# A two-layer transformer kernel: wide forms of three small matmul groups in the mixer, another job order, and experts' choices added into two regions of DRAM

## The edit

Four things. `key_values_sum` multiplies whole 128-column blocks of k_exp by 132 columns of v_one instead of 32 by 33, and VectorE picks the diagonal blocks out of it. The parts of the maxima lie in one tile of 96 columns (48 of them used), so that one transpose per group takes the place of four; the copy is 128 columns wide, and three DMAs write the rows instead of four. The logits are computed transposed, with a zero-padded gate matrix of 32 columns as weights, then copied by ScalarE and transposed back. And a row's second choice is added into a second region of `src_dram`, cleared in the local attention stage; the load brings both regions, and VectorE adds them. The wait between the adds of two tiles is gone. Besides, the order of the jobs in `body` is another one on all five engines.

```diff
 def local_attention_block(...)
+                sp.dma_start(src_dram[bass.ds(b * S + T, S), :].rearrange("(p r) d -> p r d", p=P),
+                             no_rows.rearrange("p (r d) -> p r d", d=ROW)[:, 0:NT, 0:D]).then_inc(zero_filled, 16)
...
 def mixer_block(...)
-        max_part = sb("max_part", [P, NT, REP, 3], BF16)
-        maxT = sb("maxT", [3 * REP, 2, S], BF16)
+        max_part = sb("max_part", [P, 2 * NMP], BF16)
+        max_parts = max_part[:, 0:NMP].rearrange("p (j h t) -> p t h j", j=3, h=REP)
+        maxT = sb("maxT", [NMP, 2, P], BF16)
...
             def max_rows(b, g):
                 sp.wait_ge(maxT_ready, b * HKV + g + 1)
-                for h in range(REP):
-                    sp.dma_start(q_stack[K_SCORE:K_FULL, REP * g + h, :], maxT[3 * h:3 * h + 3, g % 2, :])\
-                        .then_inc(max_in[g], 16)
+                for j in range(3):
+                    sp.dma_start(q_stack[K_SCORE + j:K_SCORE + j + 1, REP * g:REP * (g + 1), :]
+                                 .rearrange("j h (t n) -> j (h t) n", t=NT),
+                                 maxT[REP * NT * j:REP * NT * (j + 1), g % 2, :]).then_inc(max_in[g], 16)
...
+            def copy_logits(b):
+                act.wait_ge(logits_done, b + 1)
+                act.activation(logitT[:, :], bank(m, RB)[:, 0:P], ACT.Copy).then_inc(logitT_ready, 1)
...
             def key_values_sum(b):
                 for c in range(C):
                     for t in range(NT):
-                        for j in range(P // HPAIR):
-                            g = c * (P // HPAIR) + j
-                            mm = pe.matmul(bank(m, LB)[HPAIR * j:HPAIR * (j + 1), c * (HPAIR + 1):(c + 1) * (HPAIR + 1)],
-                                           k_exp[:, t, HPAIR * g:HPAIR * (g + 1)], v_one[:, t, g, :],
-                                           start=(t == 0), stop=(t == NT - 1))
+                        mm = pe.matmul(bank(m, LB)[:, c * GRAM:(c + 1) * GRAM], k_exp[:, t, c * P:(c + 1) * P],
+                                       v_one[:, t, c * (P // HPAIR):(c + 1) * (P // HPAIR), :]
+                                       .rearrange("p g n -> p (g n)"), start=(t == 0), stop=(t == NT - 1))
...
             def transpose_max(b, g):
-                for t in range(NT):
-                    mm = pe.transpose(bank(m, IB).bitcast(BF16)[0:3 * REP, t * P:(t + 1) * P],
-                                      max_part[:, t, :, :].rearrange("p h j -> p (h j)"), m.ident_bf[:, :])
-                mm.then_inc(maxT_done, 1)
+                pe.transpose(bank(m, IB).bitcast(BF16)[0:2 * NMP, 0:P], max_part[:, :], m.ident_bf[:, :])\
+                    .then_inc(maxT_done, 1)
...
             def logits(b):
-                for t in range(NT):
-                    for c in range(C):
-                        mm = pe.matmul(bank(m, RB)[:, t * E:(t + 1) * E], srcT[:, c, t * P:(t + 1) * P],
-                                       gate_w[:, c, :], start=(c == 0), stop=(c == C - 1))
+                for c in range(C):
+                    for t in range(NT):
+                        mm = pe.matmul(bank(m, RB)[VW * t:VW * (t + 1), 0:P], gate_cols[:, c, :],
+                                       srcT[:, c, t * P:(t + 1) * P], start=(c == 0), stop=(c == C - 1))
                 mm.then_inc(logits_done, 1)
+
+            def transpose_logits(b):
+                pe.wait_ge(logitT_ready, b + 1)
+                pe.transpose(bank(m, RB)[:, P:2 * P], logitT[:, :], m.ident[:, :]).then_inc(logit_rows, 1)
...
 def experts_block(...)
-        src = sb("src_e", [P, 2, NT, D])
+        src = sb("src_e", [P, 2, TOPK, NT, D])
...
             def load_src(b):
-                sp.dma_start(src[:, b % 2, :, :], src_dram[b * S:(b + 1) * S, :].rearrange("(t p) d -> p t d", p=P))\
-                    .then_inc(src_in[b % 2], 16)
+                for k in range(TOPK):
+                    sp.dma_start(src[:, b % 2, k, :, :],
+                                 src_dram[k * T + b * S:k * T + (b + 1) * S, :].rearrange("(t p) d -> p t d", p=P))\
+                        .then_inc(src_in[b % 2], 16)
...
                 for t in range(RT):
-                    if t == 0 and i:
-
-                        pool.wait_ge(sent[(i - 1) % WB], 16 * RT * ((i - 1) // WB + 1))
-
...
-                dve.tensor_copy(place[:, u, :], xe[:, i % XB, :, D]).then_inc(place_ready, 1)
...
+                dve.scalar_tensor_tensor(out=place[:, u, :], in0=second[:, :], scalar=float(T), in1=xe[:, i % XB, :, D],
+                                         op0=ALU.mult, op1=ALU.add).then_inc(place_ready, 1)
...
             def stats(b):
+                for h in range(2):
+                    step(dve.tensor_tensor(pair(b, h), pair(b, h), src[:, b % 2, 1, 2 * h:2 * h + 2, :]
+                                           .rearrange("p t d -> p (t d)"), ALU.add))
+                step.settle()
```

More of the change, by code:

```diff
@@ L34 @@
 HPAIR = 2 * DH1
+GRAM = P // HPAIR * (HPAIR + 1)
 EPS_DEN = 1e-6
@@ L66 @@
 VW = 32
+NMP = 3 * REP * NT
 class Steps:
@@ L2114, in body @@
             def body(b, par, part):
+                if part(1):
+                    store_keys(b + 1)
                 if part(0):
@@ L2323, in body @@
                     normalise_first(b + 3)
+                if part(-2):
+                    scatter(b - 2, par, 3)
                 if part(2):
                     add_branch(b + 2, 0)
+                if part(-2):
+                    scatter(b - 2, par, 4)
+                    scatter(b - 2, par, 5)
+                if part(2):
                     add_branch(b + 2, 1)
+                if part(-2):
+                    scatter(b - 2, par, 6)
+                    scatter(b - 2, par, 7)
             for b in range(-3, -1):
@@ L2518, in body @@
                     exps(b, 0, 0)
+                    exps(b, 0, 1)
+                    exps(b, 0, 2)
+                    exps(b, 0, 3)
+                    exps(b, 1, 0)
+                if part(-1):
+                    copy_weighed(b - 1, 3)
                 if part(2):
                     modulate(b + 2, 0)
-                if part(0):
-                    exps(b, 0, 1)
-                if part(2):
                     modulate(b + 2, 1)
                 if part(0):
[L2526 to L2530, removed]
+                    exps(b, 1, 1)
                 if part(2):
@@ L2538, in body @@
                 if part(0):
[L2539 to L2540 removed]
                     exps(b, 2, 0)
[L2542 to L2551 removed]
+                    exps(b, 2, 1)
+                    copy_max(b, 1)
+                    exps(b, 2, 2)
+                    exps(b, 2, 3)
+                if part(1):
+                    modulate2(b + 1, 0)
+                if part(0):
                     exps(b, 3, 0)
[L2553 to L2554 removed]
+                if part(1):
+                    modulate2(b + 1, 1)
                 if part(0):
@@ L2569, in body @@
                 if part(1):
-                    first_part(b + 1, 0)
+                    second_part(b + 1, 0)
                 if part(0):
                     exps(b, 4, 3)
[L2573 to L2577, removed]
+                if part(-1):
+                    copy_o2T(b - 1, 0)
                 if part(2):
                     key_value_parts(b + 2, 0)
+                if part(0):
+                    exps(b, 5, 0)
+                    exps(b, 5, 1)
                 if part(1):
@@ L2591, in body @@
                 if part(0):
+                    exps(b, 6, 0)
+                if part(2):
+                    query_exp(b + 2, 1)
+                    query_exp(b + 2, 0)
+                if part(0):
                     exps(b, 6, 1)
                     copy_max(b, 2)
-                if part(1):
-                    second_part(b + 1, 1)
-                if part(0):
                     exps(b, 6, 2)
                     exps(b, 6, 3)
+                if part(2):
+                    key_value_parts(b + 2, 1)
+                if part(0):
                     exps(b, 7, 0)
@@ L2601, in body @@
                     exps(b, 7, 2)
+                    exps(b, 7, 3)
+                if part(-1):
+                    rms_seed(b - 1)
                 if part(2):
-                    key_value_parts(b + 2, 1)
+                    key_value_parts(b + 2, 2)
                 if part(0):
-                    exps(b, 7, 3)
                     exps(b, 8, 0)
+                if part(2):
+                    key_exp(b + 2, 0)
+                if part(0):
                     exps(b, 8, 1)
@@ L2643, in body @@
                     exps(b, 11, 3)
+                if part(1):
+                    first_part(b + 1, 2)
+                if part(0):
                     exps(b, 12, 0)
@@ L2649, in body @@
                     exps(b, 12, 2)
-                if part(1):
[L2651 to L2657, removed]
+                    exps(b, 12, 3)
+                if part(3):
+                    first_seed(b + 3)
+                if part(0):
+                    exps(b, 13, 0)
```

(222 more changed lines are left out.)

402 lines of the change are left out of this document (138 added, 264 removed).

## The computation

```python
# linear attention of layer 1 (16 heads of 16)
qf = jax.nn.elu(q) + 1.0
kf = jax.nn.elu(k) + 1.0
k_sum = jnp.sum(kf, axis=-2)
denom = jnp.sum(qf * k_sum[:, :, None, :], axis=-1, keepdims=True) + EPS
kv = jnp.einsum('bhsd,bhse->bhde', kf, v)
out = jnp.einsum('bhsd,bhde->bhse', qf, kv) / denom

# feed-forward branch of layer 1
src = _rmsnorm(x + _gqa(x, qw, qb, kw, kb, vw, vb, ow, ob), norm1_w)
src = src + _moe(src, gate_w, w1, w2)
return _rmsnorm(src, norm2_w)

# _moe, T = 8192 rows, 8 experts, TOP_K = 2
probs = jax.nn.sigmoid(x_flat @ gate_w)
_, sel = jax.lax.top_k(probs, TOP_K)
w_topk = jnp.take_along_axis(probs, sel, axis=1)
w_topk = w_topk / (jnp.sum(w_topk, axis=-1, keepdims=True) + 1e-06)
# rows are placed by expert up to its capacity, pass w1, gelu and w2,
out_w = out_rep * w_topk.reshape(-1)[:, None]
return out_w.reshape(T, TOP_K, D).sum(axis=1).reshape(B, S, D)
```

## The kernel as it stood

| what | value |
| --- | --- |
| time, median of 3 runs | 3264.03 us (3258.34 to 3270.96) |
| profiled execution: its own time, its span | 3275.82 us, 3274.1 us |
| busy over the span: PE, DVE, ACT, POOL | 92%, 67%, 49%, 37% |
| mixer, 1800 to 1900 us: PE, DVE, ACT busy | 98.70, 83.65, 68.84 us of 100 |
| mixer, 2400 to 2500 us: PE busy | 96.91 us of 100 |
| mixer's end, 2560 to 2620 us: PE busy, granted clock | 51.36 us of 60, 0.89 |
| experts, 2740 to 2800 us: PE busy, DMA share, rate | 60.00 us of 60, 0.87, 231 GB/s |
| experts, 2920 to 2980 us: PE busy, DMA share, rate | 54.09 us of 60, 0.79, 206 GB/s |
| experts, 2980 to 3040 us: PE busy, DMA share, rate | 51.28 us of 60, 0.87, 235 GB/s |

### Its profile

The page is one execution under the profiler, slowest core; times in us unless marked ns, Lnnn a source line. Parts: engine busy times, 40 slices in busy tenths (PEclk is TensorE's granted clock), DMA queues, the critical chain, the costliest instruction groups (busy, mean ns, idle before and its releaser), DMA issues. The chain is left out here.

```text
span 3274.1 us, 59846 instructions
## 1 busy us (share of the span) xinstructions
PE 3027.8 (92%) x20262; PEld 1870.4 (57%) x20262; DVE 2182.0 (67%) x6629; ACT 1589.0 (49%) x3518; POOL 1203.4 (37%) x1522
## 2 busy tenths in 40 slices
PE   6799999999998986999999999999998859998896
PEld 3566667667665653344444444444443348887785
DVE  6777777777762224788888888888887633544445
ACT  3466565565641113566667677676665511111110
POOL 2123232232333114234444444444443224444445
PEclk8899999999999997899999999999999979999998
DMA  8110010100125961122222222222222138878884
GB/s 272 5 49 27 26 50 26 50 25 26 50 68 168 310 210 48 54 62 74 75 75 75 74 74 74 75 76 76 76 75 71 52 102 218 246 212 230 225 219 131
DMA packets 269401, 338.17 MB, mean 103 GB/s; under 512 B 43952, under 2 KB 218659, under 8 KB 269105
## 3 DMA queue, kind: packets, MB, share of 16 engines
q1 hardware_dynamic: 240112, 296.62, 28.7%
q0 software_dynamic: 28464, 34.71, 5.3%
q10 hardware_dynamic: 544, 3.15, 0.3%
HBM read 225.77 MB, written 113.95 MB: 104 GB/s over the span
## 5 line engine op out<-in xcount | busy, mean ns | idle before, releaser
L2841 DVE TENSOR_REDUCE negmax<-psum 128x1 f32<-128x512 f32 x1024 | 667.6, 683 | 163.1 <-PE psum L3394 149.5
L2459 ACT ACTIVATE pT<-psum 128x512 f32<-128x512 f32 x1024 | 576.1, 595 | 291.7 <-PE psum L3423 199.9
L3394 PE MATMUL psum<-k_stack,q_stack 96*128 96x512 bf16 x1024 | 359.1, 389 | 20.8 <-DVE negmax L2841 17.9
L3423 PE MATMUL psum<-q_stack,k_stack 99*128 99x512 bf16 x1024 | 361.4, 384 | 15.9 <-ACT pT L2459 9.8
L4013 POOL DMA_INDIRECT src_rows<-ye,place x142 | 224.6, 1582 | 329.6 <-DVE place L4049 178.3
L4030 ACT ACTIVATE actT_x<-psum 128x512 f32<-128x512 f32 x142 | 84.8, 597 | 480.9 <-PE psum L4147 467.9
L940 ACT ACTIVATE probs<-probs,negmax 128x256 f32<-128x256 f32 x512 | 252.8, 495 | 123.4 <-DVE negmax L1031 121.8
L4147 PE MATMUL psum<-xT_x,w_x 128*128 128x256 f32 x1136 | 266.3, 389 | 30.9 <-DVE xT_x L4040 30.3
L3437 PE MATMUL psum<-pT,v_tile 128*32 128x512 f32 x2048 | 269.5, 610 | 1.0 <-ACT pT L2459 1.0
L4159 PE MATMUL psum<-w_x,actT_x 128*128 128x256 f32 x1136 | 256.6, 379 | 0.0
L4147 PEld LDWEIGHTS psum<-xT_x,w_x 128*128 128x128 f32 x1136 | 215.9, 195 | 62.7 <-DVE xT_x L4040 34.5
(11 more groups left out here) (402 smaller groups left out, 5588.3 us busy)
## 6 DMA issues: line engine op xcount, KB each, us to landing
w_x<-in_L_ffn_w_dram SPq DMA_DIRECT2D x142, 512.0 KB
w_e<-in_L_ffn_w_dram SPq DMA_DIRECT2D x46, 1024.0 KB, 7.0
q_stacks<-q_part SPq DMA_DIRECT2D x192, 128.0 KB
q_stack<-q_stacks SPq DMA_DIRECT2D x64, 384.0 KB, 4.4
padded<-w_e SPq DMA_DIRECT2D x32, 650.0 KB, 6.2
xe<-padded SPq DMA_DIRECT2D x71, 260.0 KB
gate_rows<-mods SPq DMA_DIRECT2D x66, 256.0 KB, 3.4
x<-in_L_attn_x_dram SPq DMA_DIRECT2D x16, 512.0 KB, 8.3
```

Of the source, the lines that this page charges most:

```text
L2459: act.activation(pT[:, 4 * (s % 2) + r, :], bank(m, 2 + n % 2), ACT.Exp, scale=float(DHQ) ** -0.5)\
L2841: dve.tensor_reduce(negmax[:, p // REP, h:h + 1], bank(m, max_bank(b, 16 * g + p)), AX.X, ALU.max, negate=True).then_inc(max_read, 1)
L3394: pe.matmul(bank(m, max_bank(b, 16 * g + p)), q_stack[0:K_SCORE, h, t * P:(t + 1) * P], k_stack[0:K_SCORE, g, :], start=True, stop=True).t ...
L3423: pe.matmul(bank(m, 2 + n % 2), k_stack[:, g, kc * P:(kc + 1) * P], q_stack[:, REP * g + r, :], start=True, stop=True).then_inc(sT_done, 1)
```

## Measured

New time over old: 0.9839, so faster.

The changed kernel takes 3212.97 us (median of 4 runs, 3209.35 to 3214.19), against 3265.09 us for the kernel before in the same comparison. The ratio is 0.9839, with a 95% interval of 0.9818 to 0.986. Timed again on another chip it took 3212.75 us, a ratio of 0.9843 (0.983 to 0.9857).

A forecast was written before the change was run, and what follows sets the result against it. TensorE was taken to bound most of the mixer and nearly fill the experts' stage, losing 30.9 us to VectorE's copy. 3264 - 13 (forms) - 4 (order) - 20 (experts' waits) + 3 (second region) = 3230 us, 8 in 10 between 3204 and 3262.

The forecast's parts named there:

- The experts' part: Experts' stage: 20 us gained from shorter waits, less some 3 us for the second region's load and sum; 17 us given.
- the mixer: Mixer: three changed forms net 0.8 us per batch, 13 us over 16 batches, plus 4 us from the job order.
- I take 20 of the 30.9 us: Experts' stage: with adds of tiles no longer waiting, 20 of TensorE's 30.9 us waiting for VectorE's copy before L4147 go.
- The loss of 3 us at the end: End of the kernel: the second region's load and sum cost some 3 us.
- The way to the other side: Second region's 8.4 MB delay weights and rows, new order wins nothing: 3264 - 13 + 33 = 3284 us; slower given 0.09.
- the wide key-value sums: Mixer: 16 wide records take 1.84 us against 0.77 for 64 small ones, adding 1.1 to 1.2 us per batch.
- the logits' matmuls: Mixer: 16 records of 128 columns into four column groups take 0.45 us; with the transpose back, logits save 1.0 us.
- a transpose of the maxima: Mixer: one transpose instead of four takes 0.08 us per group instead of 0.32, saving 0.96 us per batch.
- The transpose back of the logits: Mixer: transposing the logits back takes some 0.25 us, counted within the logits' saving of 1.0 us.
- The bound: Over most of the mixer TensorE bounds: busy 98.7% of a steady stretch, with short waits for VectorE.
- 13 us for the forms: Mixer: maxima and logits save, key-value sums lose; net 0.8 us per batch, 13 us over 16 batches.
- 4 for the order: Mixer: the new job order gives 4 us more, unable to win much from 1.3% of idle time.

## Review

### Why the prediction came out as it did

The forecast was 3230 us, and 3213 us were measured: it lay inside the range of 3204 to 3262, on the side that was forecast, but the gain was half as large again, and it came from another place. The experts' part had been given 17 us and brought 47; the mixer had been given 17 and brought 4. That the two misses went opposite ways, and left the sum 17 us off, is luck.

**The main cause of the outcome is the wait between two tiles' adds in the experts' stage.** With the experts' part alone, on the old mixer, the kernel took 3215.2 us against 3262.2 us for before, which is 47 us of the 50 to 52 that the whole change brings. With that part and the wait put back it took 3275.1 us, slower than before. In the kernel before GpSimd issued the adds of a tile only when those of the last had landed. The rows' places lie in three buffers, so VectorE's place copy of a tile must wait until the adds of the third tile back have landed. VectorE waited for them 144.6 us in all, and everything behind the copy in its order came late: the weighing of the down output, and the row copy that TensorE's up matmuls need. Without the wait VectorE waits for TensorE (160.9 us), and TensorE is busy 60.00 us of 60 in four of five stretches from 2800 to 3100 us. The Trainium skill, on the page DMA: Bandwidth & Descriptors, in its Rules for kernel authors, says that an accumulating DMA reads its destination and writes it later, and that another accumulate's write in between is lost. In one region a row's two choices, added by two tiles, meet in the same bytes, and the wait keeps them apart; in two regions each row of a region gets one add at most. No run here shows the loss itself.

**The step that failed in the experts' stage is the size of the gain, "I take 20 of the 30.9 us".** The stage from the first to the last up matmul shrank by 40.4 us. The idle time before the up matmuls went from 30.9 to 1.2 us, so nearly all of it came back and not two thirds. And idle time has a second price that I had left out: after a wait of 3.71 us the granted clock was 0.66 over the next 5 us, and a group of matmuls took 5.41 us instead of 3.62. It did not follow every wait: 3 of 14 were followed by a slow group, and after the longest, 3.73 us, the group took 3.72 us. Over the stage the up matmuls' busy time went from 266.3 to 258.2 us. That is 29.7 and 8.1, or 37.8 of the 40.4 us. The Trainium skill says on the page TensorE: Matmul & The Clock Gate, in What's actually happening, that the array's clock has two levels, 1.2 and 2.4 GHz, and that an idle array falls to the lower one; the trace agrees, with a granted clock of 0.66 averaged over the 5 us that hold the slow group.

**The loss of 3 us at the end, from the second region's load and sum, did not show.** From the start of the last up matmul to the end the traces have 36.2 us before, 32.3 after, and 32.5 with the experts' part alone. With that part and the wait put back it was 40.1 us. So the load and the sum do cost 3.9 us there, about as forecast, and the missing wait gives back 7.6. Over the whole kernel the second region costs 12.9 us where the wait stays.

**The way to the other side did not happen.** It had the second region's 8.4 MB delay weights and rows, which its sum put at 33 us where the traffic by itself had been worked out as 36. From 2800 to 3100 us the DMA share rose to 0.93 to 0.99 and the rate to 268 to 278 GB/s, and after its first up matmul TensorE waited for no DMA. The DMA engines did not bound the stage at 87%, and not at 99% either.

**In the mixer the rows were costed well and the sum was wrong.** The forecast had 1.84 us for the wide key-value sums, 0.45 for the logits' matmuls and 0.08 for a transpose of the maxima; the trace has 1.80, 0.45 and 0.06. The transpose back of the logits, put at 0.25, took 0.11. The bound was right too: with the narrow key-value sums put back into the changed kernel it took 3194.6 us, 18.1 us less by the medians of two chips and 15 by the ratios to before, and a batch was 1.0 us shorter in the trace. Yet the forecast of 13 us for the forms and 4 for the order became 3.8 us for both together (3216.6 us without them, 3212.8 us with them, on one chip). The wide forms in the old order took 3217.6 us, which is no gain over none of them.

What had been left out is the neighbours. Most of the narrow transposes of the maxima had stood beside other narrow matmuls. In the kernel before, eight records of weighing, which are 32 columns wide, take 0.88 us when a 12-column transpose follows them, and 1.00 us when a full-width group does; two records of scores take 0.44 us, and 0.52 or 0.53 when a narrow group follows. A change between a 32-column form and a full one costs some 0.1 us on each side. Three of a batch's four transposes of the maxima follow a weighing. With wide ones that change is paid there, three times 0.11 us, and weighing rose from 15.35 to 15.70 us per batch with the order of jobs kept. All the scores rose from 30.28 to 30.56, and waits from 1.25 to 1.56; a narrow group follows scores 15 times per batch without the wide forms and 14 times with them, so the change of width does not explain the scores, and the cause of these 0.59 us stays open. The 0.94 us together, with the 1.10 of the sums, eat the 1.74 that the maxima and the logits give back. The Trainium skill, on the page TensorEngine Tiling (Array Packing), in Key Properties, says that changing the tiling mode drains TensorE. The 0.1 us at each side of a narrow group agree with it.

The new order takes the waits down to 0.57 us per batch, from 1.56 with the same forms in the old order, but it sets all 16 weighings apart from one another, and weighing and scores cost 0.61 us more. A batch is 0.83 us shorter for it, some 13 us over the mixer, and 4.8 us are left in the kernel's time, by medians from two chips. In the traces the last batches' drain, from the last sum's copy to the list of tiles, is 194.4 us in the new order and 188.1 in the old one. But the old order with the narrow forms has 191.6 to 195.6 us there in three traces and 206.7 in the profiled execution of before, so a difference of 6 is not far above the scatter. That the drain's order costs the rest was not tried by itself.

### What to carry to other kernels

Where one engine in a hand-written order waits for something slow, count what stands behind it in its order, and price the bottleneck's idle time twice: once as idle, once as the slow clock that can follow. A wait that guards a read-modify-write can be removed by giving the writers separate destinations, and the extra load and sum are cheap as long as they hide behind the bottleneck (here 12.9 us with the wait kept, and without it a single gap of 1.2 us in TensorE's work). Before a narrow matmul group is replaced by fewer wide ones, compare start to start rather than counting instructions, and look at the groups beside it: here one of three replacements was a loss of 15 to 18 us.

### What the runs showed of the hardware

- Sixty-four records of 128 x 33 fp32 into four column groups take 0.70 us from start to start, 11 ns each; 16 records of 132 columns at full width take 1.80 us. With the number of records cut to a quarter the time rose by a factor of 2.6.
- Going from a full-width group to a 32-column one and back costs TensorE about 0.1 us each way (two records 0.52 us instead of 0.44; eight narrow records 1.00 instead of 0.88).
- The core's DMA engines ran at a share of 0.99 and 274 GB/s over 60 us while TensorE was busy all 60 us with weights that those engines brought.
- One wait of 3.71 us was followed by a mean granted clock of 0.66 over 5 us, while after one of 3.73 us it was 1.00 over 5 us.
